# Subtracting the softmax maximum with one more matmul instead of a VectorE pass

## The diff under test

The maxima are written negated (`low`). A further matmul M, identity times `low` broadcast along the rows, adds them to the scores in their PSUM bank. ACT then takes the exponential from that bank into `prob`, and it is ACT that frees the bank. DVE's subtracting pass and its step on `vec_step` are gone. M0 to M7 get places in PE's order, and five of the eight exponentials get places one unit earlier.

```diff
@@ -52,7 +52,7 @@
 ZS_AT = (52, 53, 4, 5)
 CAP_AT, STEP_AT = (38, 39, 47, 48), (40, 41, 49, 50)
 
-EXP_AT = (3, 14, 19, 22, 36, 39, 46, 48)
+EXP_AT = (3, 13, 19, 21, 36, 38, 45, 47)
 TURNED_AT = (9, 19, 23, 28, 38, 42, 48, 52)
 YR_AT, YZ_AT = 2, (3, 3, 4, 4)
 H_AT, TH_AT = (7, 7, 8, 8), (9, 10)
@@ -68,9 +68,9 @@
 ADD_AT = (53, 54, 59, 60)
 
 BEHIND = {
-    -1: ("S0", "Z2", "Z3"), 0: ("YN", "S1"), 1: ("T0", "OUT"), 2: ("O", "S2"), 3: ("S3", "T1", "PV0", "X"),
-    4: ("T2", "U0"), 5: ("PV1", "U1", "T3", "PV2"), 6: ("U2", "PV3", "U3", "S4"), 7: ("XD", "S5"),
-    8: ("DT0", "T4", "DT1", "PV4", "T5"), 9: ("S6", "S7", "PV5", "DT2"), 10: ("T6", "DT3", "PV6"),
+    -1: ("S0", "Z2", "M0", "Z3"), 0: ("YN", "S1"), 1: ("T0", "OUT", "M1"), 2: ("O", "S2"), 3: ("M2", "S3", "T1", "PV0", "M3", "X"),
+    4: ("T2", "U0"), 5: ("PV1", "U1", "T3", "PV2"), 6: ("U2", "PV3", "U3", "S4"), 7: ("XD", "M4", "S5"),
+    8: ("M5", "DT0", "T4", "DT1", "PV4", "T5"), 9: ("S6", "S7", "PV5", "M6", "DT2"), 10: ("M7", "T6", "DT3", "PV6"),
     11: ("Z0", "T7", "Z1"), 12: ("XN", "PV7"), 13: ("Q0", "Q1", "K0", "K1", "V0", "B0", "B1"),
     14: ("V1", "V2", "V3", "B2", "B3"),
 }
...
@@ -175,7 +175,7 @@
         xn, xm, qh = sb("xn", P, DC, TOK), sb("xm", P, DC, TOK), sb("qh", P, DC, TOK)
         kk = sb("kk", P, DC, NB, 2, T)
         vv = sb("vv", P, NB, PAIRS, VW)
-        smax = sb("smax", P, 2, 2 * SUB)
+        low = sb("low", P, 2, 2 * SUB)
         prob, probT = sb("prob", P, 2, TOK), sb("probT", P, 2, TOK)
         rsum = sb("rsum", P, 2, 2 * QD, 2)
         u2k = sb("u2k", P, 2, TOK)
@@ -215,7 +215,7 @@
         xb_ready = sem("xb_ready")
         group_ready = sem("group_ready")
         emptied = [sem("emptied0"), sem("emptied1")]
-        p_ready = sem("p_ready")
+        low_ready, lowered = sem("low_ready"), sem("lowered")
         t_ready, t_emptied = sem("t_ready"), sem("t_emptied")
         y_ready, o_ready = sem("y_ready"), sem("o_ready")
         y_emptied = [sem("y_emptied0"), sem("y_emptied1")]
@@ -499,9 +499,11 @@
                 if half == 1:
                     ins.then_inc(products.taken_sem(f"{name}{c}"), 1)
 
-            def exp_pair(j, products, pr):
-                products.taken(act, f"S{pr}")
-                nc.scalar.activation(prob[:, pr % 2], prob[:, pr % 2], ACT.Exp).then_inc(p_ready, 1)
+            def exp_pair(j, products, in_tr, pr):
+                act.wait_ge(lowered, j * PAIRS + (pr + 1))
+                if pr >= 2:
+                    in_tr.ready(act, f"T{pr - 2}")
+                nc.scalar.activation(prob[:, pr % 2], products.bank(f"S{pr}"), ACT.Exp).then_inc(products.taken_sem(f"S{pr}"), 1)
 
             def take_probT(j, products, pr):
                 products.ready(act, f"T{pr}")
...
@@ -762,14 +764,12 @@
                     ins = v.tensor_tensor(vv[rows, 2 * s:2 * s + 2, :, L * o:L * o + L], src, msk, ALU.mult)
                 ins.then_inc(products.taken_sem(f"V{s}"), 1)
 
-            def shift_scores(j, products, in_tr, pr):
+            def greatest_scores(j, products, pr):
                 products.ready(vec, f"S{pr}")
+                if pr >= 2 or not isinstance(j, int) or j > 0:
+                    vec.wait_ge(lowered, j * PAIRS + (pr - 1))
                 sc = products.bank(f"S{pr}").rearrange("p (a m) -> p a m", m=T)
-                link(v.tensor_reduce(smax[:, pr % 2], sc, AX_X, ALU.max))
-                if pr >= 2:
-                    in_tr.ready(vec, f"T{pr - 2}")
-                v.tensor_tensor(prob[:, pr % 2].rearrange("p (a m) -> p a m", m=T), sc,
-                                smax[:, pr % 2].unsqueeze(2).broadcast_to([P, 2 * SUB, T]), ALU.subtract).then_inc(products.taken_sem(f"S{pr}"), 1)
+                v.tensor_reduce(low[:, pr % 2], sc, AX_X, ALU.max, negate=True).then_inc(low_ready, 1)
 
             def take_y(j, ch, sh):
 
...
@@ -1003,8 +1003,14 @@
                                        kk[rows, m, b].rearrange("p o m -> p (o m)"), start=False, stop=True, skip_group_check=True)
                 ins.then_inc(group_ready, 1)
 
-            def turn_probs(j, products, pr):
-                pe.wait_ge(p_ready, j * PAIRS + (pr + 1))
+            def lower(j, products, pr):
+
+                pe.wait_ge(low_ready, j * PAIRS + (pr + 1))
+                rhs = low[:, pr % 2].unsqueeze(2).broadcast_to([P, 2 * SUB, T])
+                t.matmul(products.bank(f"S{pr}").rearrange("p (a m) -> p a m", m=T), ident[:], rhs, start=False, stop=True, skip_group_check=True).then_inc(lowered, 1)
+
+            def turn_probs(products, front_products, pr):
+                front_products.taken(pe, f"S{pr}")
                 products.free(pe, f"T{pr}")
                 for s in range(SUB):
                     ins = t.transpose(tr[:, s * P:s * P + P], prob[:, pr % 2, s * P:s * P + P], ident[:])
@@ -1101,8 +1107,10 @@
             def attention_piece(a, work, kind, m):
                 if kind == "S":
                     scores(a, work.front, work.last.front, m)
+                elif kind == "M":
+                    lower(a, work.front, m)
                 elif kind == "T":
-                    turn_probs(a, work.tr, m)
+                    turn_probs(work.tr, work.front, m)
                 elif kind == "PV":
                     attend(a, work.tr, m)
 
...
@@ -1159,7 +1167,7 @@
 
 VEC_SILU, VEC_GATE = 5, 14
 VEC_DONE = VEC_GATE + 8 + IC + 8 + 4
-VEC_AHEAD, VEC_ATTENTION, VEC_MIDDLE = 1, PAIRS + 4, 2 + IC * (TAPS - 2)
+VEC_AHEAD, VEC_ATTENTION, VEC_MIDDLE = 1, 4, 2 + IC * (TAPS - 2)
 
 
 def vec_steps_before(i):
```

More of the change, by code:

```diff
@@ L88, in members @@
 def members(kinds, in_tr):
-    names = ("C0", "C1", "C2", "C3") + tuple(p for p in ORDER if p != "OUT" and p[:2] != "PV")
+    names = ("C0", "C1", "C2", "C3") + tuple(p for p in ORDER if p != "OUT" and p[0] != "M" and p[:2] != "PV")
     own = [p for p in names if any(p == k or p.rstrip("01234567") == k for kind in kinds for k in KINDS[kind])]
@@ L610, in attention_step @@
                 if k in EXP_AT:
-                    exp_pair(a, products, EXP_AT.index(k))
+                    exp_pair(a, products, in_tr, EXP_AT.index(k))
                 if k in TURNED_AT:
@@ L876, in attention_step @@
                 if k in SHIFT_AT:
-                    shift_scores(a, products, in_tr, SHIFT_AT.index(k))
+                    greatest_scores(a, products, SHIFT_AT.index(k))
                 for part in range(4):
@@ L1149, in body @@
                                 ahead_piece(i + 3, work.front, name)
-                        elif kind in ("S", "T", "PV"):
+                        elif kind in ("S", "M", "T", "PV"):
                             if work.attention:
```

## What the kernel has to compute

```python
# first layer (attention)
xn = layer_norm(x, norm_w, norm_b)
q = (xn @ q_w + q_b).reshape(Bx, Tx, H, -1)
k = (xn @ k_w + k_b).reshape(Bx, Tx, H, -1)
att = jnp.einsum('bnhl,bmhl->bnmh', q, k)
att = att + (1.0 - mask) * -1000000.0
att = jax.nn.softmax(att, axis=2)
v = ((xn @ v_w + v_b) * src_mask[:, :, None]).reshape(Bx, Tx, H, -1)
y = jnp.einsum('bnmh,bmhl->bnhl', att, v).reshape(Bx, Tx, Dx)
h = layer_norm(y, sb_norm_w, sb_norm_b) * (1.0 + scale) + shift
x = x + (jax.nn.silu(h) @ out_w + out_b)
...
# second layer (Mamba), its scan over time
dA = jnp.exp(dt_t[:, :, None] * A)
h = h * dA + (dt_t * u_t)[:, :, None] * B_t[:, None, :]
y = jnp.einsum('bdn,bn->bd', h, C_t)
```

## Where the time went without the edit

| | |
|---|---|
| time, median of 3 runs | 3167.08 us (3166.49 to 3167.22) |
| span of the profiled execution | 3165.1 us |
| DVE busy | 2652.6 us (84%) |
| PE busy | 2257.0 us (71%) |
| POOL busy | 1906.2 us (60%) |
| ACT busy | 1601.0 us (51%) |
| chain that ended last | DVE 35%, PE 22%, issue 18%, POOL 11%, ACT 6%, DMA 4% |

### Its profile

One profiled execution on the slowest core, in us unless ns is written; L12 is line 12 of the kernel. 1 busy time (PEld: TensorE's weight loads), 2 busy tenths in 40 slices (PEclk: granted clock), 3 DMA queues, 4 the chain that ended last, 5 costly groups with the idle time before them and its releaser, 6 DMA issues.

```text
span 3165.1 us, 38458 instructions
## 1 busy us (share of the span) xinstructions
PE 2257.0 (71%) x10760; PEld 1013.2 (32%) x10760; DVE 2652.6 (84%) x3676; ACT 1601.0 (51%) x2836; POOL 1906.2 (60%) x1284
## 2 busy tenths in 40 slices
PE   3887686867868676686777768676786868766454
PEld 2443232333323333242333324233332333322121
DVE  2348979899797989979798897989989798998988
ACT  1456455455545546455554645555455554645432
POOL 0006666666656666655666666666665666667687
PEclk8888787877878778797877878887787877777765
DMA  4032222423313242323323322242331324233331
GB/s 125 8 95 53 63 51 68 107 60 86 80 47 73 60 107 67 80 59 70 77 60 86 87 62 51 69 105 60 86 80 47 73 60 105 62 80 80 79 74 33
DMA packets 167163, 227.63 MB, mean 72 GB/s; under 512 B 31264, under 2 KB 83520, under 8 KB 167040
## 3 DMA queue, kind: packets, MB, share of 16 engines
q1 hardware_dynamic: 167040, 226.41, 29.8%
HBM read 175.37 MB, written 50.99 MB: 72 GB/s over the span
## 4 chain that ended last, share of the span: by engine, by line
DVE 35%; PE 22%; issue 18%; POOL 11%; ACT 6%; DMA 4%; SPq 3%; DVEq 1%; ACTq 0%; POOLq 0%
DVE hp L837 15%; POOL bu L437 8%; DVE hp L846 6%; PE front L970 5%; DMA rep<-staged 4%; PE acc L1076 4%; PE front L1061 3%; DVE pre L804 3%; DVE u L813 2%; PE yb L1087 2%; PE front L983 2%; POOL hp L446 2%; ACT da L592 2%; SPq L335 2%; DVE stats L740 1%
## 5 line engine op out<-in xcount | busy, mean ns | idle before, releaser
L437 POOL TENSOR_TENSOR bu<-rep,b_rep 128x512 f32<-128x512 f32 x1024 | 1582.2, 1553 | 1055.0 <-DVE hp L837 781.4
L837 DVE TENSOR_TENSOR_SCAN hp<-da,bu 128x512 f32<-128x512 f32 x1024 | 1235.2, 1211 | 187.5 <-ACT da L592 165.7
L592 ACT ACTIVATE da<-rep,a_col 128x504 f32<-128x504 f32 x1024 | 695.5, 684 | 574.9 <-DVE hp L837 496.7
L1076 PE MATMUL acc<-hp,sel_red 128*32 128x512 f32 x2048 | 410.5, 886 | 379.9 <-DVE hp L846 379.8
L846 DVE TENSOR_TENSOR hp<-hp,c_rep 128x512 f32<-128x512 f32 x832 | 603.4, 726 | 0.4
L970 PE MATMUL front<-xm,w_in 128*128 128x512 f32 x512 | 312.7, 743 | 67.1 <-DVE prob L771 46.9
L998 PE MATMUL front<-mask_bias,sel_b 128*128 128x512 f32 x256 | 196.7, 860 | 164.0 <-DVE pre L804 94.0
L446 POOL TENSOR_TENSOR hp<-hp,c_rep 128x512 f32<-128x512 f32 x192 | 270.9, 1411 | 10.9 <-DVE hp L837 10.8
L1076 PEld LDWEIGHTS acc<-hp,sel_red 128*32 128x32 f32 x2048 | 47.6, 128 | 565.0 <-DVE hp L846 316.5
L1002 PEld LDWEIGHTS front<-kk,qh 32*64 32x64 f32 x2048 | 151.5, 172 | 140.3 <-issue 140.3
L1002 PE MATMUL front<-kk,qh 32*64 32x128 f32 x2048 | 192.7, 344 | 0.0
(11 more groups left out here) (111 smaller groups left out, 3156.4 us busy)
## 6 DMA issues: line engine op xcount, KB each, us to landing
rep<-staged SPq DMA_DIRECT2D x512, 256.0 KB, 6.6
staged<-stage SPq DMA_DIRECT2D x64, 512.0 KB, 2.9
xt<-in_x SPq DMA_DIRECT2D x16, 512.0 KB, 3.8
gate<-gate_rows SPq DMA_DIRECT2D x32, 256.0 KB, 4.0
xz<-in_x SPq DMA_DIRECT2D x16, 512.0 KB
x_rows<-xt SPq DMA_DIRECT2D x16, 512.0 KB, 4.8
x_keep<-x_rows SPq DMA_DIRECT2D x16, 512.0 KB, 4.6
out_x<-gate SPq DMA_DIRECT2D x16, 512.0 KB, 3.2
```

The costliest lines, as they stand in the source:

```text
L437: nc.gpsimd.tensor_tensor(bu[:, k % BU_RING], rep4[:, c % 2, 1, q], b_rep[:, g], ALU.mult).then_inc(bu_ready, 1)
L592: nc.scalar.activation(seqs(da[k % 2][:])[:, :, 1:T], seqs(rep4[:, c % 2, 0, q])[:, :, 1:T], ACT.Exp, scale=a_col[:, u:u + 1]).then_inc(da ...
L837: v.tensor_tensor_scan(hp[:, k % HP_RING], da[k % 2][:], bu[:, k % BU_RING], 0.0, ALU.mult, ALU.add).then_inc(scanned, 1)
L1076: ins = t.matmul(acc[SD * q:SD * q + SD], sel_red[:], hp[:, (n * QD + q) % HP_RING], start=False, stop=(n % NG == NG - 1), tile_position=( ...
```

## Expected

The prediction took DVE to bound the kernel where attention runs: about 6 us gained less 3 us lost (2.5 waiting, 0.5 banks) a tile, 48 us in all, giving 3118 us, range 3070 to 3175.

## Timing with the edit

New time over old: 1.0546, so slower.

The changed kernel takes 3342.59 us (median; 3339.81 to 3344.54), the kernel before beside it 3167.15 us: a ratio of 1.0546, 95% interval 1.0531 to 1.0561. It is 175 us slower; the forecast was 48 us faster.

What follows compares the result with a forecast made beforehand.

Steps and rivals of the forecast that it cites:

- DVE bounds the kernel, and removing its pass of 88.5 us frees 90 to 105 us.: Attention stretches: dropping DVE's maximum-subtracting pass and its hop saves about 6 us a tile, 90 to 105 us over 16 tiles.
- The matmul goes into PE's idle time and costs 1.12 us.: New PE matmul between maximum and exponential: 1.12 us per pair, 143 us in all, in PE's idle time, no DVE time.
- Only the four pairs whose exponential stands one unit behind its maximum cost something, 2.5 us a tile.: Pairs at units 3, 21, 45, 47: DVE waits up to 1.2 us each, 4.8 us a tile at most, half taken.
- The score banks are held longer: 0.5 us a tile.: Front banks stay held until ACT's exponential has read them; 0.5 us allowed a tile.
- The other side: PE late to the matmul, ACT holding back decays at eight pairs: 9.6 us a tile lost, about 3225 us; slower: 0.15.

## Review

### Why the prediction was wrong

**Main cause.** The kernel became 175 us slower for two reasons. The larger is the new matmul: with it and the waits for it left out, the kernel took 3235.4 us instead of 3348.7 (both without six of ACT's waits that are met already, which changed the time little: 3348.7 against 3342.6 us), that is 113 us less, more than the 82 us of DVE work that the change removed. The other is a pause of about 8 us on ACT at each of the loop's 11 jumps back, since ACT's code had moved: with ACT's code made shorter and the matmul kept, the kernel took 3272.8 us instead of 3342.6, that is 70 us less, and the pause was gone. Against these two the change gained almost nothing: with the matmul left out and the pause still there, the kernel took 68 us more than before (3235.4 against 3167.3 us), and the pause cost 70 to 81 us in the runs that took it away or brought it in, which leaves an estimated gain of 2 to 13 us. The parts were measured in separate runs and are not meant to add up exactly.

**"DVE bounds the kernel, and removing its pass of 88.5 us frees 90 to 105 us."** This step failed. The pass went, and the next scan does start 0.60 us after the maximum started, where it had been 1.43. DVE is busy 81.8 us less. But the room turned into waiting: DVE waited 424.5 us for decays, against 165.7. Even with the new matmul left out it waited 298.3 us for them, 133 us more than before; some 66 to 75 us of that is the pause (so much it added to this wait when it was brought into the kernel before), and only the estimated 2 to 13 us above were gained. DVE, busy for 27.9 of 30 us in the stretch that the prediction looked at, is the bound only as long as the engines that feed it keep their lead, and the change spent that lead.

**"The matmul goes into PE's idle time and costs 1.12 us."** This step failed too, and it is the larger error: left out, the matmul gave back 113 us. PE is idle 28 to 29% of the time, but its idle time is in front of waits and not where the work was put. With the new matmul left out and one of the same shape put ahead of the maximum, so that nobody waited for it between maximum and exponential, the kernel took 68 us more than with neither (3303.1 against 3235.4 us). PE works through its list in order, and the transposes came later (ACT's copies waited 122.6 us for them, against 70.4), and so did the scores (the maximum waited 45.2 us, against 24.0). Nor is 1.12 us the price: that was a row at a granted clock of 1.00. The product it was taken from averages 1.54 us in the kernel before (196.7 us for 128), the new matmul 1.50 (192.2 us for 128), and at a granted clock of 0.50 it took 2.07.

**"Only the four pairs whose exponential stands one unit behind its maximum cost something, 2.5 us a tile."** That a decay waits on ACT behind a late exponential was right, but it was sized from the shortest chain and for these four pairs alone. The sum came out near all the same, which is luck: 2.5 us a tile make 40 us in all, and having the matmul between maximum and exponential, instead of ahead of the maximum, cost 46 us on top of the 68 (3348.7 against 3303.1 us). In the seventh pair PE was still in another product for 0.4 us, the matmul took 2.07 us, and DVE waited 2.54 us instead of 1.2. And at the third pair, whose exponential has two units of room, time was lost as well, by another way: PE made the matmul, the next scores and only then the transpose of the second pair, and DVE waited 3.58 us for the decay behind ACT's copy of it (1.64 us before).

**"The score banks are held longer: 0.5 us a tile."** Not isolated by a run. With the matmul left out, PE waited 119.5 us for banks that ACT's exponentials free, against 104.3 us for those that DVE's pass freed before: 15 us more of waiting, about 1 us a tile, and how much of it reached the time is not known. That run also shows ACT waiting 149.0 us at its exponentials, five of which were moved one unit earlier (95.4 us before). Which of the two kept the removed pass from paying was not tried: no run put the exponentials back to their old places.

**The pause was not thought of at all.** What ACT's instructions cost to fetch was not in the sum. Adding six waits that are already met to the kernel before made it 79 us slower (3246.3 us), and moving its unchanged loop back by four instructions 81 us slower (3247.1 us). Both show ACT idle for 81.0 and 91.6 us in 11 rounds at the jump back and 151 packets of fetched instructions instead of 96; all runs with the pause have 139 to 151 packets, the two kernels without it 95 and 96. The end of the loop lay at ACT's instruction 700 without the pause and at 704 with it; the changed kernel had it at 728, with the pause, and at 680, without it, once its ACT code was made shorter. The Trainium skill, on the page "Runtime: NRT & Kernel Launch", section "Instruction fetch mechanics", states that the instruction memory of most engines holds two blocks of 256 instructions and that a taken jump out of these two stalls until the block is fetched. The traces agree in kind: by that rule a loop of 326 instructions fits in two blocks in some places and touches a third when it is moved, though where the blocks begin is not seen in a trace. The length of the stall, 7 to 9 us with other DMA traffic under way (a mean DMA share of 0.75 in one window of 13 us around it), is from the traces alone.

**The other side.** The prediction's way to a slower time was that PE comes late to the matmul and ACT, waiting for it, holds back the decays at all eight pairs by 1.2 us each, for 3225 us. It was right in kind: ACT waited for the matmul ahead of 114 of its 128 exponentials. With the pause taken away the changed kernel stands at 3272.8 us, 48 us above that figure. Its chance of 0.15 was too low: the sum took the matmul at its length at the high clock and the gain in full.

### What to carry to other kernels

Moving work from a full engine to one that is half idle pays only if the receiving engine's order has a gap at that place, and if no third engine stands in between with work of others behind it: follow the chain to what feeds the full engine, and price it at the low clock and with the piece that PE is in. Where an engine runs a loop of some hundreds of instructions (326 to 336 here), count the instructions up to the loop's end before and after a change, and look for "issue" in front of the first instruction of the loop; waits that another wait implies can be taken out, here for 70 us.

### What the runs showed that was not expected

Four instructions ahead of a loop of 326 cost 2.5% of the kernel (3166.6 to 3247.1 us), a pause of 7 to 9 us at each jump back. Only ACT showed it here: DVE's loop is longer (451 instructions in the kernel after), as is PE's, and in that kernel neither stands still for more than 0.2 us at its jump back. Whether their loops escape it by their place or by something else is left open.
